# Ternary weights quantized by rows and turned on TensorE, PSUM by banks, attention weights stationary, new orders

### What does this kernel compute?

```python
x = x + xattn0(layernorm(x), ctx)          # 32 query heads of 8, 8 key heads, keys = values = ctx
x = x + moe(layernorm(x))                  # 8 experts, top 2, and a shared one; 256 -> 128 -> 256
x = x + xattn1(layernorm(x), ctx)          # 16 heads of 16, causal; Wq, Wkv, Wout
x = x + ffn(layernorm(x))                  # 256 -> 1024 -> 256, both layers bitlinear

def weight_quant(w):                       # one scale for each output row
    scale = clip(mean(abs(w), axis=-1, keepdims=True), 1e-5, None)
    return clip(round(w / scale), -1, 1), scale.T

def bitlinear(x, w):
    w_q, scale = weight_quant(w)
    return einsum('bsd,hd->bsh', activation_quant(x), w_q) * scale
```

### What was edited?

The weights of D now come in as they are, output rows on the partitions. ScalarE's absolute value adds up each row as it goes (S1, S2); GpSimd makes thresholds from the row sums (T1, T2) and marks what lies above and below them (W1, W2) in bf16; TensorE turns the marks with a unit matrix and a negative one, which adds them to the ternary weights; ScalarE copies these out. TensorE also spreads the row scales over all partitions (R1, R2). In C, the exponentials of a head are stationary and its values (16 columns and one of ones) move, with tokens on the partitions of the result, so C7's copy and C8's turning are gone. PSUM is eight banks; a list says which bank each part takes. The orders of all engines and the fillers are new (72 fillers before, 42 now).

```diff
-    "C6.0": (1, "PC", 1), "C6.1": (1, "PC", 2), "C7.0": (0, "OC", 1), "C8": (0, "oC", 1),
+    "C6.0": (2, "PC", 1), "C6.1": (2, "PC", 2), "C7.0": (1, "oC", 1),
...
 FILL = """
-    K1/0:16 A1.0/0:3 A2.0/0:1 A3.0/0:8 A4.0/0:3 A6.0/1:1 C9/0:4 D1/0:2 C10/1:2 D1/1:16 D2.0/1:2 D4/0:9 D3.0/1:3
-    D3.1/1:2
+    K1/0:14 A1.0/0:7 A2.0/0:2 A1.0/1:2 A2.3/0:1 A2.1/1:1 D1/1:12 D2.0/1:1 D3.0/1:1 D3.1/1:1
     """
...
     "tensor": """
...
-        K3.0/1 C4.1/0 K3.1/1 C1/1 C5.0/0 C2/1 C5.1/0 C6.0/0 S2/0 C6.1/0 C3.0/1 C3.1/1 C7.0/0 C4.0/1 C7.1/0 C4.1/1 C8/0
-        C9/0 C5.0/1 C10/0 C5.1/1 C6.0/1 C6.1/1 C7.0/1 C7.1/1 D1/0 C8/1 D2.0/0 D2.1/0 C9/1 C10/1 D1/1 D2.0/1 D3.0/0
-        D2.1/1 D3.1/0 D4/0 D3.0/1 D3.1/1 D4/1
...
+        K3.1/1 C2/1 W1.2/0 C5.1/0 W1.3/0 C6.0/0 C3.0/1 C3.1/1 C6.1/0 C4.0/1 C7.0/0 C7.1/0 C4.1/1 C9/0 C5.0/1 C10/0 C5.1/1 C6.0/1
+        R1.1/0 C6.1/1 C7.0/1 D1/0 C7.1/1 D2.0/0 D2.1/0 C9/1 W2.0/0 C10/1 W2.1/0 W2.2/0 W2.3/0 D1/1 D2.0/1 D3.0/0 D2.1/1 D3.1/0
+        R2/0 D4/0 D3.0/1 D3.1/1 D4/1
...
     "scalar": """
...
-        B4/1 B5.1/1 C2/0 K3.1/0 B5.2/1 C3.1/0 K3.0/1 C1/1 C5.0/0 C2/1 C6.0/0 C6.1/0 C3.1/1 C7/0 C9/0 C6.0/1 C6.1/1 G/0 C7/1
-        D1/0 C9/1 D2.0/0 D2.1/0 D1/1 D2.0/1 D2.1/1 D3.0/0 D3.1/0 D3.0/1
...
+        C2/0 K3.1/0 B5.2/1 W1.0/0 C3.1/0 K3.0/1 W1.1/0 C1/1 C5.0/0 C2/1 W1.2/0 W1.3/0 C6.0/0 R1.0/0 C6.1/0 C3.1/1 C9/0 C6.0/1
+        R1.1/0 C6.1/1 D1/0 G/0 C9/1 D2.0/0 D2.1/0 W2.0/0 W2.1/0 D1/1 D3.0/0 D2.0/1 D2.1/1 D3.1/0 W2.2/0 W2.3/0 R2/0 D3.0/1
...
-def ring_uses(which, size):
+def bank_uses():
+    at, user, signals = {}, [None] * BANKS_OF_PSUM, [0] * BANKS_OF_PSUM
     for part, tile in PROGRAM["tensor"]:
+        if part in PARTS:
+            b, n = BANK_OF[part, tile], PARTS[part][0]
+            prior = []
+            for k in range(b, b + n):
+                if user[k] is not None and user[k] not in prior:
+                    prior.append(user[k])
+                user[k] = (part, tile)
+            signals[b] += 1
+            at[part, tile] = (b, signals[b], prior)
...
-        VC = each("VC", [P, H1, SLOT])
+        VC = each("VC", [P, H1, HD1 + 1])
...
         @block.tensor
-            def S1(s, u, b):
-                mm(ps[:], ones[:], f_sum[:, b * BANK:(b + 1) * BANK], start=True, stop=True).then_inc(full, 1)
+            def rows_of_scales(s, scale, k0, n):
+                ps, full = s.fill()
+                for k in range(n):
+                    last = mm(ps[:, k * P:(k + 1) * P], scale[:, k0 + k:k0 + k + 1].broadcast_to([P, P]), ident[:], start=True, stop=True)
+                last.then_inc(full, 1)
+            def turned_signs(dst, over, under):
+                mm(dst, over, identb[:], start=True, stop=False)
+                return mm(dst, under, minusb[:], start=False, stop=True)
+            def W1(s, u, j):
+                ps, full = s.fill()
+                c, h = divmod(j, 2)
+                s.wait("f1_tern", 2 * h + 2)
+                for i in range(FC // 2):
+                    k = h * FC // 2 + i
+                    last = turned_signs(ps[:, i * P:(i + 1) * P], f1_over[:, k, c * P:(c + 1) * P], f1_under[:, k, c * P:(c + 1) * P])
+                last.then_inc(full, 1)
...
                 s.wait("PC", j + 1)
-                for i in (2 * j, 2 * j + 1):
-                    for k in range(4):
-                        h = 4 * i + k
-                        last = mm(ps[SLOT * k:SLOT * (k + 1), i * P:(i + 1) * P], VC[u][:, h, :], PC[u][:, h, :], start=True, stop=True)
+                for h in range(8 * j, 8 * j + 8):
+                    last = mm(ps[:, h * SLOT:h * SLOT + HD1 + 1], PC[u][:, h, :], VC[u][:, h, :], start=True, stop=True)
...
-            def C8(s, u):
-                s.wait("OC")
-                for i in range(4):
-                    last = transpose(ps[:, i * P:(i + 1) * P], OC[u][:, i * P:(i + 1) * P], ident[:])
...
         @block.scalar
-                op(f1q[:, j, :], f1[:, j, :], ACT.Sign).then_inc(S["f1_sign"][0], 1)
-                op(f1[:, j, :], f1[:, j, :], ACT.Abs, scale=2.0).then_inc(S["f1_abs"][0], 1)
+                for k in range(4 * j, 4 * j + 4):
+                    op(f1q[:].rearrange("p c (k d) -> p (c k) d", d=D)[:, k, :], f1[:, k, :], ACT.Abs, accum_out=row1["sum"][:, k:k + 1]).then_inc(S["f1_sum"][0], 1)
...
-            def C7(s, u):
-                ps = s.read("C7.0")
-                copied(s, OC[u][:], ps[:], "OC")
+            def W1(s, u, j):
+                ps = s.read()
+                copied(s, f1q[:, j // 2, j % 2 * BANK:(j % 2 + 1) * BANK], ps[:], "f1q")
...
         @block.gpsimd
-            def SA1(s, u):
-                g.tensor_tensor(f_sum[:], f1[:, 0, :], f1[:, 1, :], ALU.add).then_inc(S["f_sum"][0], 1)
-            def SQ1(s, u, j):
-                w = f1[:, j // 2, j % 2 * BANK:(j % 2 + 1) * BANK]
-                g.tensor_tensor(w, w, f1s[:, j % 2 * BANK:(j % 2 + 1) * BANK], ALU.subtract).then_inc(S["f1_over"][0], 1)
+            def W1(s, u, j):
+                s.wait("f1_rows")
+                for k in (2 * j, 2 * j + 1):
+                    g.tensor_scalar(f1_over[:, k, :], f1[:, k, :], row1["half"][:, k:k + 1], None, ALU.is_gt)
+                    last = g.tensor_scalar(f1_under[:, k, :], f1[:, k, :], row1["minus"][:, k:k + 1], None, ALU.is_lt)
+                last.then_inc(S["f1_tern"][0], 1)
...
         @block.vector
-            def S1(s, u, b):
-                scale_of(s.read()[:], f1s[:, b * BANK:(b + 1) * BANK], D, "f1_scale")
-            def ternary(s, f, over, dst, j):
-                v.scalar_tensor_tensor(out=dst, in0=over, scalar=0.0, in1=dst, op0=ALU.is_gt, op1=ALU.mult).then_inc(S[f"{f}q"][0], 1)
             def C8(s, u):
-                ps = s.read()[:].rearrange("p (h c) -> p h c", c=SLOT)
+                ps = s.read("C7.0").rearrange("p (h c) -> p h c", c=SLOT)
```

More of the change, by code:

```diff
@@ L62 @@
 MASK = -3.0e38
-SMALL_RING, BIG_RING = 4, 2
+BANKS_OF_PSUM = 8
 PARTS = {
[15 rows of a table removed]
[17 rows of a table added]
 }
@@ L93 @@
-        C9/0 C5.0/1 C10/0 C5.1/1 C6.0/1 C6.1/1 C7.0/1 C7.1/1 D1/0 C8/1 D2.0/0 D2.1/0 C9/1 C10/1 D1/1 D2.0/1 D3.0/0
-        D2.1/1 D3.1/0 D4/0 D3.0/1 D3.1/1 D4/1
+        K1/0 A1.0/0 A1.1/0 A2.0/0 A2.1/0 A1.0/1 A2.2/0 A2.3/0 A3.0/0 A1.1/1 A2.0/1 A3.1/0 A4.0/0 A3.2/0 A4.1/0 A2.1/1 A3.3/0
+        A4.2/0 A3.0/1 A2.2/1 A4.3/0 A2.3/1 A5.0/0 A3.1/1 A4.0/1 A5.1/0 A3.2/1 A4.1/1 A3.3/1 A6.0/0 A4.2/1 A6.1/0 A4.3/1 K2/1
+        A5.0/1 A5.1/1 K2/0 B1/0 A6.0/1 A6.1/1 B2/0 B3/0 B1/1 B4/0 B5.0/0 B2/1 B5.1/0 B3/1 K3.0/0 B5.2/0 B6.0/0 B5.0/1 B6.1/0
@@ L98 @@
-        A4.1/1 K2/1 A4.2/1 A4.3/1 B1/0 S1.0/0 B2/0 S1.1/0 B3/0 B4/0 B5.0/0 B5.1/0 B1/1 S2.0/0 B5.2/0 B2/1 S2.1/0 B3/1
-        B4/1 B5.1/1 C2/0 K3.1/0 B5.2/1 C3.1/0 K3.0/1 C1/1 C5.0/0 C2/1 C6.0/0 C6.1/0 C3.1/1 C7/0 C9/0 C6.0/1 C6.1/1 G/0 C7/1
-        D1/0 C9/1 D2.0/0 D2.1/0 D1/1 D2.0/1 D2.1/1 D3.0/0 D3.1/0 D3.0/1
+        A1h/0 K1/0 A1h/1 A1.1/0 A1.0/1 A3.0/0 A1.1/1 A3.1/0 A4.0/0 A4.1/0 A3.3/0 A4.2/0 A4.3/0 A3.1/1 A4.0/1 A5.1/0 A4.1/1
+        A4.2/1 A4.3/1 K2/1 B1/0 S1.0/0 B2/0 S1.1/0 K2/0 B3/0 B1/1 S2.0/0 B4/0 B2/1 B5.1/0 B5.0/0 B3/1 B5.2/0 S2.1/0 B4/1 B5.1/1
@@ L105 @@
-        D0/0 D0/1
+        Z1/0 A0/0 Z2/0 Z0/0 A0/1 A2.0/0 A2.1/0 KV/0 A2.2/0 A2.3/0 A2.0/1 A2.1/1 A2.2/1 A2.3/1 B0/0 B0/1 T1/0 K3/0 W1.0/0 W1.1/0
+        W1.2/0 T2/0 W1.3/0 K3/1 C0/0 C0/1 C4.0/0 C4.1/0 W2.0/0 W2.1/0 W2.2/0 W2.3/0 C4.0/1 C4.1/1 D0/0 D0/1
         """,
     "vector": """
-        A0/0 Z/0 A0n/0 KS/0 A1l/0 A0/1 A1.0/0 A0n/1 A2.0/0 A2.1/0 A1l/1 A2.2/0 A2.3/0 A2.0/1 A3.2/0 A2.1/1 A3.0/1 A5.0/0
-        A2.2/1 A2.3/1 K2/0 A6.0/0 A3.2/1 A6.1/0 A3.3/1 B0/0 K2/1 A5.0/1 B0n/0 K3.0/0 A5.1/1 A6.0/1 B2/0 B2s/0 A6.1/1
@@ L110 @@
-        B0/1 B3/0 B0n/1 S1.0/0 B4/0 S1.1/0 SF1.0/0 B2/1 B6/0 B2s/1 C0/0 C0n/0 B5.0/1 B3/1 C1/0 B4/1 C2/0 SF1.1/0 C3.0/0
-        SF1.2/0 B6/1 C0/1 C4.0/0 C0n/1 C4.1/0 K3.1/1 SF1.3/0 C5.1/0 C2/1 S2/0 C3.0/1 SF2.0/0 C4.0/1 C8/0 C4.1/1 C5.0/1
-        SF2.1/0 C10/0 C5.1/1 D0/0 D0m/0 D0n/0 SF2.2/0 SF2.3/0 C8/1 D2.0/0 D2.1/0 D2c.0/0 C10/1 D0/1 D0m/1 D2c.1/0 D0n/1
+        Z/0 A0/0 KS/0 A0n/0 A0/1 A1l/0 A0n/1 A1.0/0 A1l/1 A2.0/0 A2.1/0 A2.2/0 A2.3/0 A2.0/1 A3.2/0 A2.1/1 A3.0/1 A2.2/1 A2.3/1
+        A5.0/0 A3.2/1 A3.3/1 A6.0/0 A6.1/0 B0/0 A5.0/1 B0n/0 A5.1/1 K2/1 A6.0/1 A6.1/1 B0/1 B0n/1 B2/0 K2/0 B2s/0 B3/0 B4/0 B2/1
@@ L113 @@
+        B2s/1 B3/1 B5.0/1 K3.0/0 B6/0 C0/0 C0n/0 C1/0 B4/1 C2/0 C3.0/0 B6/1 C0/1 C4.0/0 C0n/1 C4.1/0 K3.1/1 C2/1 C5.1/0 C3.0/1
+        C4.0/1 C8/0 C4.1/1 C5.0/1 C10/0 D0/0 C5.1/1 D0m/0 D0n/0 C8/1 D2.0/0 D2.1/0 D2c.0/0 C10/1 D0/1 D0m/1 D2c.1/0 D0n/1
         D2d.0/0 D2d.1/0 D2.0/1 D2.1/1 D2c.0/1 D2c.1/1 D2d.0/1 D2d.1/1 D3.1/1 D4/0 D4/1
@@ L115 @@
 }
+BANKS = """
+    K1/0:0 A1.0/0:0 A1.1/0:1 A2.0/0:2 A2.1/0:4 A1.0/1:0 A2.2/0:6 A2.3/0:2 A3.0/0:1 A1.1/1:0 A2.0/1:4 A3.1/0:1 A4.0/0:6 A3.2/0:0
+    A4.1/0:2 A2.1/1:6 A3.3/0:1 A4.2/0:4 A3.0/1:0 A2.2/1:2 A4.3/0:6 A2.3/1:0 A5.0/0:4 A3.1/1:5 A4.0/1:2 A5.1/0:6 A3.2/1:5
```

(202 more changed lines are left out.)

25 lines of the change are left out of this document (7 added, 18 removed), and 32 rows, old and new, of tables (PARTS, S).

### Where does the old version spend its time?

The page is one execution under the profiler, slowest core; times in us unless marked ns, Lnnn a source line. Parts: engine busy times, 40 slices in busy tenths (PEclk is TensorE's granted clock), DMA queues, the critical chain, the costliest instruction groups (busy, mean ns, idle before and its releaser), DMA issues.

```text
span 105.8 us, 1970 instructions; the slowest of 8 cores (104.4 to 105.8 us)
## 1 busy us (share of the span) xinstructions
PE 93.7 (89%) x704; PEld 55.1 (52%) x704; DVE 84.7 (80%) x203; ACT 55.0 (52%) x93; POOL 37.5 (35%) x78
## 2 busy tenths in 40 slices
PE   2999998999999769999999999989997869949970
PEld 1336455335355334797447887567755535415530
DVE  3893999888958997848595999957996868999971
ACT  5033669799889502878046763658211945015320
POOL 4207163316200816040499942607982200200000
PEclk9999999999999999999999999999999999999999
DMA  2788899999810000000000000000000000000002
GB/s 69 116 194 196 192 288 266 301 313 293 269 51 0 0 0 3 0 0 3 6 0 0 0 0 0 0 0 6 0 0 0 9 0 0 0 0 0 6 0 99
DMA packets 7946, 7.09 MB, mean 67 GB/s; under 512 B 960, under 2 KB 7872, under 8 KB 7936
## 3 DMA queue, kind: packets, MB, share of 16 engines
q1 hardware_dynamic: 7936, 6.96, 24.7%
HBM read 6.70 MB, written 0.26 MB: 66 GB/s over the span
## 4 chain that ended last, share of the span: by engine, by line
PE 60%; DVE 26%; ACT 5%; POOL 4%; issue 3%; POOLq 0%
PE small L289 10%; PE big L506 10%; PE small L536 8%; DVE neg_maxA L1072 4%; PE small L431 4%; PE small L487 4%; DVE neg_maxC L1077 3%; POOL query_stackC L841 2%; PE big L558 2%; DVE route_c L1108 2%; PE big L562 2%; PE small L525 2%; ACT PA L699 2%; PE big L476 2%; PE small L426 2%
## 5 line engine op out<-in xcount | busy, mean ns | idle before, releaser
L289 PE MATMUL small<-onesb 128*128 128x512 bf16 x68 | 19.6, 431 | 2.0 <-POOL identb L798 2.0
L699 ACT ACTIVATE PA<-big 128x1024 f32<-128x1024 f32 x12 | 12.1, 1030 | 5.9 <-PE big L562 4.8
L289 PEld LDWEIGHTS small<-onesb 128*128 128x128 bf16 x68 | 6.9, 108 | 10.2 <-issue 4.0
L722 ACT ACTIVATE tB<-big,route_half 128x128 f32<-128x128 f32 x16 | 4.6, 368 | 11.4 <-PE big L506 11.4
L1072 DVE TENSOR_REDUCE neg_maxA<-big 128x8 f32<-128x1024 f32 x8 | 9.6, 1221 | 0.8 <-PE big L457 0.7
L536 PE MATMUL small<-w2T,PA 128*128 128x256 f32 x36 | 8.6, 383 | 0.0
L506 PE MATMUL big<-w1T,xTB 128*128 128x512 f32 x16 | 7.6, 596 | 0.0
L506 PE MATMUL big<-w3T,xTB 128*128 128x512 f32 x16 | 7.5, 592 | 0.0
L536 PEld LDWEIGHTS small<-w2T,PA 128*128 128x128 f32 x36 | 6.6, 190 | 0.8
L878 POOL TENSOR_TENSOR f<-f,f_scales 128x512 f32<-128x512 f32 x4 | 5.2, 1314 | 4.3 <-DVE f_scales L1047 4.3
L883 POOL TENSOR_TENSOR f<-f,f_scales 128x512 f32<-128x512 f32 x4 | 5.4, 1378 | 3.1 <-DVE f_scales L1047 3.1
(11 more groups left out here) (197 smaller groups left out, 214.5 us busy)
## 6 DMA issues: line engine op xcount, KB each, us to landing
w1T<-in_w1T SPq DMA_DIRECT2D x1, 1024.0 KB, 10.4
w3T<-in_w3T SPq DMA_DIRECT2D x1, 1024.0 KB, 14.0
w2T<-in_w2T SPq DMA_DIRECT2D x1, 1024.0 KB, 8.2
f<-in_f1T SPq DMA_DIRECT2D x1, 1024.0 KB, 10.9
f<-in_f2T SPq DMA_DIRECT2D x1, 1024.0 KB, 10.2
x<-in_x SPq DMA_DIRECT2D x2, 128.0 KB, 3.1
WqT<-in_WqT SPq DMA_DIRECT2D x1, 256.0 KB, 8.4
WoutT<-in_WoutT SPq DMA_DIRECT2D x1, 256.0 KB, 8.1
```

The lines of the kernel that those rows point to most:

```text
L289: nc.tensor.matmul(rings[which][b][:, 0:BANK], onesb[:], onesb[:].unsqueeze(1).broadcast_to([P, BANK // P, P]), start=True, stop=True)
L699: op(dst[:, 8 * j:8 * (j + 1), :], ps[:].rearrange("p (h t) -> p h t", t=P), ACT.Exp, scale=scale).then_inc(S[name][s.tile], 1)
L722: ins = op(tB[u][:, (e0 + i) * HID:(e0 + i + 1) * HID], ps[:, i * HID:(i + 1) * HID], ACT.Tanh, scale=rt["half"][u][:, e0 + i:e0 + i + 1])
```

### How fast was the old version?

| what | value |
|---|---|
| time, median of 3 runs | 107.72 us (107.52 to 107.73) |
| span of the profiled execution | 105.8 us, slowest of 8 cores (104.4 to 105.8) |
| PE busy | 93.7 us (89%), 704 matmuls |
| DVE busy | 84.7 us (80%) |
| ACT busy | 55.0 us (52%) |
| POOL busy | 37.5 us (35%) |
| granted TensorE clock | full on all cores (mean 0.998 to 1.000) |
| chain that ended last | PE 60%, DVE 26%, ACT 5%, POOL 4%, issue 3% |
| fillers in the profile (L289) | 19.6 us of PE, 68 single-bank records |

### What happened to the run time?

New time over old: 1.127, so slower.

The kernel became slower: 121.29 us (121.21 to 121.58) against 107.66 us (107.52 to 107.73), a ratio of 1.127 (95% interval 1.126 to 1.129), 13.6 us more. The forecast was 106.2 us, faster. A run over 1.5% above the fastest of its kernel, or with the cores of one die over 1% longer at a lower clock, counts as slow, and ratios go by the other runs alone.

A forecast was written before the change was run, and what follows sets the result against it. TensorE bounds about 38 to 63 us, then TensorE, VectorE's maxima and GpSimd alternate, with VectorE's arithmetic in the last 15 us. 1.6 + 0.6 + 2.4 + 1.0 - 2.9 - 1.2 = 1.5 us faster: 106.2 us, range 103.8 to 108.6.

The forecast's parts named there:

- The load taken off GpSimd: Small VectorE product at L1108, 2.32 us beside a 128x1024 GpSimd addition: with the addition gone, 1.6 us back.
- The new value product: Per-head 128x128 f32 loads, about 110 ns a record: 7.0 us against 2.6, of which 2.9 us lost where TensorE limits.
- 2.4 us given back: Tile 1: ScalarE's value-product copy and the turning back fall out, the table load moves into a gap: 2.4 us gained.
- the forecast's own terms: Value product: 41 ns a record before; the full-size load 80 ns longer in the rows (189 against 109).
- ScalarE's table load: Tile 1: 1.28 us, ahead of the value-product copy; forecast to move into a gap, within the 2.4 us gain.
- VectorE's relief: Eight ternary products and three scalings fall out, some 9 us; 1.0 us counted, mainly ahead of the last stage.
- less on TensorE in the expert stage: Two f32 statistics products (0.86 us a pair) leave TensorE's solid stretch; about 0.6 us stays after later turned signs.
- the new turning and spreading products: Turned signs and spread scales: some 5 us new TensorE work, half in gaps, less dropped fillers: 1.2 us lost.
- the routing product: The small VectorE product at L1108, counted as 1.6 us back with the GpSimd addition gone.
- The way to slower: Full-size f32 loads fail to overlap, 190 ns each, 12 us on TensorE's path at 70 to 88 us: 109.3 us; slower 0.25.

### Why was the prediction wrong?

The forecast was 106.2 us; the kernel took 121.29 us. The main cause is one that the forecast did not contain: GpSimd's comparisons of the weights with their thresholds. The change gives GpSimd 24 of them, 0.93 us for 128x256 and 1.57 us for 128x512 elements, 27.4 us in all, and they stand in its queue ahead of tiny operations on which all other engines wait. With the comparisons cut to 16 columns and everything else kept, the kernel took 109.4 us: 11.9 of the 13.6 us are theirs, with what TensorE's clock lost behind the waits. With every comparison kept and only GpSimd's order changed it took 111.97 us: 9.3 us are the place in the queue.

Point by point:

- **The load taken off GpSimd, 1.6 us: here the forecast failed.** It saw that a GpSimd addition of 128x1024 elements held up a VectorE product of 128x8 elements, and counted its removal. The removal was real (the product took 0.18 us, 2.32 before), but the product ended at 37.25 us against 37.17 before; the new orders start the routing 2.2 us later (35.06 against 32.84 us). The step that failed is what was not done next: the forecast took GpSimd's old work out and put the new at nothing, with no reason given, nor looked at what stands behind it. VectorE's normalization in the second attention waited 6.1 us for an rstd, and TensorE 5.4 us for the split maxima. GpSimd was busy only 39% of the span; the share said nothing of this.
- **The half clock.** It was in no term. TensorE stood idle 4.4 us from 52.8 us on and 5.4 us from 83.2 us on, and the rows behind each gap show the granted clock at 0.50, that is 1.2 instead of 2.4 GHz. In the first gap the clock fell at 56.0 us, while TensorE stood idle. The Trainium skill, in "TensorE: Matmul & The Clock Gate", Part 1, says that a monitor gates the clock by how busy TensorE has lately been, between these two levels. The first gap agrees with that. The second fall is not the gap's: it came at 83.3 us, 0.1 us after TensorE had stopped, and on two other cores more than 1 us before TensorE stopped. It came shortly after TensorE had done the new product with the values for tile 0 (78.2 to 81.9 us). With fillers in the gaps and nothing else changed the kernel took 118.25 us, 3.0 us less; TensorE was then busy at this place, and the clock fell all the same, at the end of this product (79.5 us).
- **The new value product, 2.9 us on the path against 2.4 us given back.** A head's attention weights are now loaded (128x128 in f32) and its 17 columns of values move. The time of one record came out as forecast, 110 ns against 109 ns measured at the full clock, but in part by luck: the forecast's own terms, 41 ns and 80 ns more for the load, make 121 ns. The forecast's net of 0.5 us was not: with the comparisons cut, putting the old product back brought 109.4 us to 104.89 us, so the new one costs 4.5 us net. Two things were mis-sized. With the comparisons cut, its records grew to 8.9 us (7.0 forecast) because TensorE's clock fell to the half in them, though TensorE was busy by its records without a gap, and a stretch of 6.7 us from within the product of tile 1 on (83.4 to 90.1 us) ran at 0.50. And the 1.28 us of ScalarE's table load, booked as a gain of the missing copy, needed no new product: with the old product, and the copy ordered ahead of the load, the load is at 82.9 to 84.2 us beside TensorE's turning back.
- **VectorE's relief, 1.0 us, less on TensorE in the expert stage, 0.6 us, and the new turning and spreading products, 1.2 us lost.** With the routing product they sum to 2.0 us gained. With the comparisons cut and the old value product the kernel took 104.89 us, 2.7 us less than before, and the gain lies ahead of the end of the expert stage. So their sum is near, but only while the comparisons are left out, and no run took one of them alone. The place of VectorE's relief was wrong: it was forecast mainly ahead of the last stage. VectorE gave up 10.3 us of work, and the last stage did not get shorter (13.8 us in this kernel against 13.7).
- **The way to slower.** It was named as weight loads that take 190 ns each, ending at 109.3 us. That mechanism is refuted: a load has 192 ns in the rows, but the loads overlap, and a record takes 109 ns. The time of the kernel with the comparisons cut, 109.4 us, is near to it by accident.

The strongest rival to the comparisons was that TensorE had been filled up by the new products. It fell: with all of TensorE's new work kept, the kernel lost 11.9 us of its 13.6.

One reservation: cutting the comparisons leaves work out. The kernel at 104.89 us shows what a version with all of them could reach in these orders if they cost nothing; it was not shown that an order exists in which they do.

### What carries over to other kernels?

When work moves to an engine with idle time, multiply out its new instructions and list the small operations behind them in that engine's queue: a share of 35% busy before said nothing of the 0.2 us operations that everybody waits for. Put such operations ahead of long ones, or cut the long ones to the length of the gaps. Before making the large operand of a product the stationary one, compare the number and width of the loads with the width of what moves: a product of 17 columns per 128x128 load keeps TensorE busy by its records and still lost it its clock here.
